# Alignment and feed-forward kernel on one core: the first backward rows padded in another place, the first late matrix and the last tile cut in two

**Profile.** The page is one execution under the profiler, slowest core; times in us unless marked ns, Lnnn a source line. Parts: engine busy times, 40 slices in busy tenths (PEclk is TensorE's granted clock), DMA queues, the critical chain, the costliest instruction groups (busy, mean ns, idle before and its releaser), DMA issues.

```text
span 1394.0 us, 20471 instructions
## 1 busy us (share of the span) xinstructions
PE 899.8 (65%) x4225; PEld 642.9 (46%) x4225; DVE 1270.1 (91%) x9593; ACT 593.7 (43%) x891; POOL 188.3 (14%) x222
## 2 busy tenths in 40 slices
PE   6979999736633333333012246456558899999998
PEld 5834343313211111323012235445446788888886
DVE  7989999999999999999999999999995887786673
ACT  4645554324223332111001167565761555565553
POOL 6200000000000000000000000110111344344332
PEclk9989999977866775555555567677678999999999
DMA  9459654545468887447201128968593010010000
GB/s 325 59 98 167 120 134 86 118 74 124 69 145 224 228 226 194 74 75 262 77 18 36 33 54 194 219 149 194 143 204 87 16 61 31 16 61 31 31 31 31
DMA packets 198814, 157.53 MB, mean 113 GB/s; under 512 B 149120, under 2 KB 154240, under 8 KB 195872
## 3 DMA queue, kind: packets, MB, share of 16 engines
q1 hardware_dynamic: 171568, 73.48, 25.4%
q0 software_dynamic: 7760, 40.39, 12.5%
q10 hardware_dynamic: 19360, 42.34, 9.2%
HBM read 80.84 MB, written 52.28 MB: 95 GB/s over the span
## 4 chain that ended last, share of the span: by engine, by line
DVE 69%; PE 23%; SPq 3%; POOL 2%; issue 1%; DMA 1%; ACT 1%; POOLq 0%; DVEq 0%; ACTq 0%
DVE rrow L1168 18%; PE ps L1049 18%; DVE reg_b L1205 15%; DVE reg_b L1209 11%; DVE rrow L1164 10%; DVE reg_b L1172 5%; DVE reg_b L1176 4%; DVE mrow L1161 4%; SPq L356 3%; PE ps L1031 2%; PE ps L1041 1%; PE ps L995 1%; PE ps L901 1%; DMA d_scratch<-reg_b 1%; DMA reg_b<-d_scratch 0%
## 5 line engine op out<-in xcount | busy, mean ns | idle before, releaser
L1205 DVE TENSOR_TENSOR_SCAN reg_b<-reg_b 128x33 fp8e4<-128x33 bf16 x1120 | 324.5, 290 | 1.9
L1168 DVE TENSOR_TENSOR_SCAN rrow<-mrow,rrow,reg_b 128x33 f32<-128x33 f32 x1120 | 319.8, 285 | 0.0
L913 PE MATMUL ps<-reg_a,reg_b 128*128 128x512 f32 x448 | 212.4, 618 | 15.7 <-ACT reg_b L640 14.9
L1161 DVE TENSOR_TENSOR mrow<-rrow 128x32 f32<-128x32 f32 x1120 | 215.6, 193 | 6.0 <-DMA reg_b<-d_scratch 4.9
L1209 DVE STREAM_SHUFFLE reg_b<-reg_b 128x1 bf16<-128x1 bf16 x1120 | 169.3, 151 | 0.0
L1164 DVE STREAM_SHUFFLE rrow<-rrow 128x1 f32<-128x1 f32 x1120 | 169.0, 151 | 0.0
L1007 PE MATMUL ps<-reg_b,identb 128*128 128x128 f16 (+1 forms) x18 | 5.0, 280 | 230.5 <-ACT reg_b L756 230.5
L913 PEld LDWEIGHTS ps<-reg_a,reg_b 128*128 128x128 f32 x448 | 83.3, 196 | 111.0 <-issue 95.1
L653 ACT ACTIVATE reg_b<-reg_b,magic 128x2048 bf16<-128x2048 f16 (+1 forms) x18 | 35.2, 1957 | 211.6 <-DVEq L1160 197.1
L1172 DVE TENSOR_TENSOR reg_b<-rrow 128x64 fp8e5<-128x64 f32 x560 | 113.0, 202 | 0.0
L1176 DVE TENSOR_TENSOR reg_b<-mrow,rrow 128x64 fp8e5<-128x64 f32 x560 | 112.9, 202 | 0.0
(11 more groups left out here) (159 smaller groups left out, 2176.3 us busy)
## 6 DMA issues: line engine op xcount, KB each, us to landing
reg_b<-in_ctx SPq DMA_DIRECT2D x16, 1024.0 KB, 9.2
d_scratch<-reg_b ACTq DMA_DIRECT2D x64, 256.0 KB, 4.7
part_scratch<-halves ACTq DMA_DIRECT2D x32, 512.0 KB, 5.8
slot<-part_scratch POOLq DMA_DIRECT2D x16, 1024.0 KB, 14.3
reg_b<-d_scratch SPq DMA_DIRECT2D x56, 256.0 KB, 7.4
reg_a<-etmp POOLq DMA_DIRECT2D x11, 1024.0 KB, 7.5
reg_a<-reg_b POOLq DMA_DIRECT2D x11, 1024.0 KB, 11.4
choice_scratch<-reg_b ACTq DMA_DIRECT2D x16, 528.0 KB, 5.6
```

What stands on the lines that cost most here:

```text
L913: pe.matmul(ps[q % 4][:, :], ctxT[n % 2][:, k, P * b:P * b + P], xnT[:, k, N * b + C * h:N * b + C * h + C], start=(k == 0), stop=False)
L1161: dve.tensor_tensor(mrow[:, r, 0:W], rrow[:, (r - 1) % RR, 1:W + 1], rrow[:, (r - 1) % RR, 0:W], ALU.min).then_inc(dve_step, 1)
L1168: dve.tensor_tensor_scan(rrow[:, r, 1:W + 2], mrow[:, r, :], dring[:, k % 2, t % TB, :], rrow[:, r, 0:1], ALU.min, ALU.add).then_inc(dve_s ...
L1205: dve.tensor_tensor_scan(ring_out[:, t % RING, 1:W + 2], choice[:, t % RING, :], ring[:, (t + 1) % RING, 1:W + 2], ring[:, (t + 1) % RING, ...
```

**Timings so far.**

| what | value |
|---|---|
| time, median of three runs | 1397.62 us |
| the profiled execution's own time | 1395.85 us |
| its span in the profile | 1394.0 us |
| VectorE busy | 1270.1 us, 91% of the span |
| TensorE busy | 899.8 us, 65% |
| ScalarE busy | 593.7 us, 43% |
| GpSimd busy | 188.3 us, 14% |
| share of the chain that ended last: VectorE, TensorE | 69%, 23% |
| GpSimd affine selects of bf16: 32 x 96, 12 x 512 | 365 ns, 624 to 631 ns |

**Reference program.**

```python
def align(small, large):                  # small = ctx, large = layernorm(x)
    D = pairwise_euclidean(small, large)
    R = dtw_cost(D)                       # R[i,j] = D[i,j] + min(R[i-1,j], R[i,j-1], R[i-1,j-1])
    i_idx, j_idx, valid = backtrack(R)    # the cheapest path from the last corner to the first
    return zeros.at[j_idx].add(small[i_idx] * valid)

x = x + vmap(align)(ctx, layernorm(x))
y = layernorm(x)
xr = mu_r * y + (1 - mu_r) * previous_token(y)
xk = mu_k * y + (1 - mu_k) * previous_token(y)
out = x + sigmoid(xr @ W_r.T) * (relu(xk @ W_k.T) ** 2 @ W_v.T)
```

**Patch.** The last block but one is padded by four selects on GpSimd as soon as it is mapped, and the first backward step that reads it waits for them. The last block is mapped and padded in two parts, its first 24 steps and its last 8. The first late matrix is built for 256 tokens, then for the next 256 behind the first layer norm. The second half of the first `xk_low` is made by VectorE in place of GpSimd. The last tile's value product goes into two banks, 256 columns each, and its output operations and stores follow by halves; the tile before it is stored by itself.

```diff
@@ -26,6 +26,8 @@
 NBLK = -(-NT // TB)
 LEN = [min(TB, NT - TB * k) for k in range(NBLK)]
 RING = 2 * TB
+
+TIP = 8
 RAW = 4
 RR = 8
 BIG = 1e30
@@ -60,6 +62,7 @@
 UNIT_AT = {STAGE_BLOCK[u // B] - 1 - u % B: u for u in range(EARLY)}
 BUILD_AFTER = {0: 1, 2: 2, 6: 3}
 EBANK = (2, 3, 6, 7)
+VALUES = ((7, 0, C),), ((7, 0, C // 2), (5, C // 2, C))
 
 
 def pair(buf, r, lo, hi):
@@ -242,6 +245,9 @@
         late_loaded = sem("late_loaded")
         fwd_block = sem("fwd_block")
         choice_mapped = sem("choice_mapped")
+        fwd_tip = sem("fwd_tip")
+        tip_below = sem("tip_below")
+        padded = sem("padded")
         choice_written = [sem("choice_written0"), sem("choice_written1")]
         choice_loaded = [sem("choice_loaded0"), sem("choice_loaded1")]
         halves_high = sem("halves_high")
@@ -438,10 +444,15 @@
                         sp.wait_ge(path_in_psum, stage)
                     for b in range(B if stage < len(STAGES) - 1 else B // 2):
                         sp.dma_start(cun[SEG * b:SEG * b + SEG], skewed(stage, b)).then_inc(cun_loaded, 16)
-            for g in range(FG):
+            for g in range(FG - 1):
                 sp.wait_ge(y_ready, FT * (g + 1))
                 sp.dma_start(out_h[g], acc[:, FT * g:FT * g + FT]).then_inc(y_written, 16)
-            sp.wait_ge(y_written, 16 * FG)
+
+            for q, lo, hi in ((0, 0, C), (1, 0, C // 2), (1, C // 2, C)):
+                n = NTILE - FT + q
+                sp.wait_ge(y_ready, n + 1 + (lo > 0))
+                sp.dma_start(out_h[FG - 1, :, q, lo:hi], acc[:, n, lo:hi]).then_inc(y_written, 16)
+            sp.wait_ge(y_written, 16 * (FG + 2))
 
         @block.gpsimd
         def _(pool):
@@ -531,6 +542,12 @@
                 pool.dma_start(parts[u % 2], part_scr[c:c + UC, :, b].rearrange("i p q c -> p i q c"))\
                   .then_inc(parts_loaded[u % 2], 16)
 
+
+            pool.wait_ge(choice_mapped, NBLK - 1)
+            for b in range(B):
+                q = choice[SEG * b:SEG * b + SEG, 0:TB, 0:W]
+                pool.affine_select(out=q, in_=q, compare_op=ALU.is_ge, fill=UP, base=SKEW * (SEG - 1) - 1,
+                                   pattern=[[-1, TB], [0, W]], channel_multiplier=-SKEW).then_inc(padded, 1)
             for a in range(4):
                 pool.wait_ge(halves_written[a], 16 * NIB)
             pool.wait_ge(fwd_block, NBLK + 1)
@@ -552,14 +569,14 @@
             load_parts(EARLY)
             load_parts(EARLY + 1)
 
-            def low_mix(g, m, dst):
-                for h in range(2):
+            def low_mix(g, m, dst, halves=range(2)):
+                for h in halves:
                     n = 4 * g + 2 * m + h
                     pool.wait_ge(mix_high, n + 1)
                     pool.tensor_tensor(dst[1][:, 2 * h:2 * h + 2], mix[:, 2 * h:2 * h + 2],
                                        dst[0][:, 2 * h:2 * h + 2].bitcast(FP32), ALU.subtract).then_inc(mix_split, 1)
 
-            low_mix(0, 0, xk)
+            low_mix(0, 0, xk, range(1))
             low_mix(0, 1, xr)
             for g in range(FG):
                 for h in range(2):
@@ -647,11 +664,19 @@
 
             def map_choices(k):
 
+                lo = 0
+                if k == NBLK - 1:
+                    lo = LEN[k] - TIP
+                    act.wait_ge(fwd_tip, 1)
+                    act.wait_ge(choice_written[k % 2], 16 * (k // 2))
+                    act.activation(choice[:, TB * (k % 2):TB * (k % 2) + lo, 0:W],
+                                   raw[:, TB * (k % RAW):TB * (k % RAW) + lo, :], ACT.Relu, bias=magic[:, 2:3],
+                                   scale=SPREAD).then_inc(tip_below, 1)
                 act.wait_ge(fwd_block, k + 2)
                 if k >= 2:
                     act.wait_ge(choice_written[k % 2], 16 * (k // 2))
-                act.activation(choice[:, TB * (k % 2):TB * (k % 2) + LEN[k], 0:W],
-                               raw[:, TB * (k % RAW):TB * (k % RAW) + LEN[k], :], ACT.Relu, bias=magic[:, 2:3],
+                act.activation(choice[:, TB * (k % 2) + lo:TB * (k % 2) + LEN[k], 0:W],
+                               raw[:, TB * (k % RAW) + lo:TB * (k % RAW) + LEN[k], :], ACT.Relu, bias=magic[:, 2:3],
                                scale=SPREAD).then_inc(choice_mapped, 1)
                 if k < NBLK - 2:
                     act.wait_ge(choice_mapped, k + 1)
@@ -1026,7 +1051,7 @@
                     j = P * (n % JT)
                     for i in range(UC):
 
-                        pe.wait_ge(late_pm_ready, UC * (b + (n >= 2 * FT)) + i + 1)
+                        pe.wait_ge(late_pm_ready, UC * (b + (n >= FT) + (n >= 2 * FT)) + i + 1)
                         for h in range(2):
                             last = pe.matmul(ps[n % 2][:, :], pm[u % 2][:, i, j:j + P], parts[u % 2][:, i, h],
                                              start=(i == 0 and h == 0), stop=(i == UC - 1 and h == 1))
@@ -1087,8 +1112,10 @@
                     pe.wait_ge(k_ready, 2 * (g + 1))
                     if n:
                         pe.wait_ge(rv_ready, n)
-                    product(ps[7][:, :], kact, lambda c: (every, c, slice(t, t + P)),
-                            wT, lambda c: (every, 2, c)).then_inc(v_in_psum, 1)
+
+                    for bank, lo, hi in VALUES[n == NTILE - 1]:
+                        product(ps[bank][:, lo:hi], kact, lambda c: (every, c, slice(t, t + P)),
+                                wT, lambda c: (every, 2, c, slice(lo, hi))).then_inc(v_in_psum, 1)
 
         @block.vector
         def _(dve):
@@ -1158,6 +1185,8 @@
                 if t % TB == 3:
 
                     dve.sem_inc(fwd_block, 1)
+                if t == NT - TIP + 3:
+                    dve.sem_inc(fwd_tip, 1)
                 dve.tensor_tensor(mrow[:, r, 0:W], rrow[:, (r - 1) % RR, 1:W + 1], rrow[:, (r - 1) % RR, 0:W],
                                   ALU.min).then_inc(dve_step, 1)
 
@@ -1179,11 +1208,14 @@
             dve.sem_inc(fwd_block, 1)
             dve.sem_clear(dve_step)
 
-            for a in range(2):
-                k = NBLK - 2 + a
-                rows = choice[:, TB * a:TB * a + LEN[k], 0:W]
-                dve.wait_ge(choice_mapped, k + 1)
-                dve.tensor_tensor(rows, rows, padm[:, TB * a:TB * a + LEN[k]].unsqueeze(2).broadcast_to([P, LEN[k], W]),
+            at = TB * ((NBLK - 1) % 2)
+            for lo, hi in ((0, LEN[-1] - TIP), (LEN[-1] - TIP, LEN[-1])):
+                rows = choice[:, at + lo:at + hi, 0:W]
+                if lo:
+                    dve.wait_ge(choice_mapped, NBLK)
+                else:
+                    dve.wait_ge(tip_below, 1)
+                dve.tensor_tensor(rows, rows, padm[:, TB + lo:TB + hi].unsqueeze(2).broadcast_to([P, hi - lo, W]),
                                   ALU.max).then_inc(dve_step, 1)
             dve.wait_ge(dve_step, 2)
             dve.wait_ge(zero_ready, 2)
@@ -1199,6 +1231,8 @@
                     if k < NBLK - 2:
                         dve.wait_ge(choice_loaded[k % 2], 16 * ((NBLK - 1 - k) // 2))
                     dve.sem_inc(bwd_block, 1)
+                if t == TB * (NBLK - 1) - 1:
+                    dve.wait_ge(padded, B)
                 if t % TB == TB - 1 and k < NBLK - 2:
 
                     dve.wait_ge(hist_ready, NBLK - 2 - k)
@@ -1291,16 +1325,22 @@
 
             def output(n):
                 dve.wait_ge(sig_ready, n + 1)
-                dve.wait_ge(v_in_psum, n + 1)
-                dve.tensor_tensor(sig[n % 2], ps[7][:, :], sig[n % 2], ALU.mult).then_inc(rv_ready, 1)
-                dve.wait_ge(rv_ready, n + 1)
-                dve.tensor_tensor(acc[:, n], acc[:, n], sig[n % 2], ALU.add).then_inc(y_ready, 1)
-
-            build(0, 0, 2 * FW)
+                for q, (bank, lo, hi) in enumerate(VALUES[n == NTILE - 1]):
+                    dve.wait_ge(v_in_psum, n + q + 1)
+                    dve.tensor_tensor(sig[n % 2][:, lo:hi], ps[bank][:, lo:hi], sig[n % 2][:, lo:hi],
+                                      ALU.mult).then_inc(rv_ready, 1)
+                    dve.wait_ge(rv_ready, n + q + 1)
+                    dve.tensor_tensor(acc[:, n, lo:hi], acc[:, n, lo:hi], sig[n % 2][:, lo:hi], ALU.add).then_inc(y_ready, 1)
+
+            build(0, 0, FW)
             mid(0)
             mid_norm(0)
             border(0)
+            build(0, FW, 2 * FW)
             token_shift(0, 0)
+
+            dve.wait_ge(mix_high, 2)
+            dve.tensor_tensor(xk[1][:, 2:4], mix[:, 2:4], xk[0][:, 2:4].bitcast(FP32), ALU.subtract).then_inc(mix_split, 1)
             token_shift(0, 1)
             border(1)
             mid(1)
```

**Effect.** Change in run time: +0.46%.

The changed kernel took 1403.18 us, the median of five runs (1401.75 to 1405.3), against 1397.62 us before (1395.47 to 1399.19). The ratio is 1.0046 with a 95% interval of 1.0033 to 1.0058, so it became slower by 4.6 to 8.1 us. The profiled execution took 1401.75 us, its span is 1399.9 us; before they were 1395.85 and 1394.0.

The account below looks back on a forecast made before the run. At three places VectorE, or what it feeds, was taken to be what the rest waits for. Gains of 2.2 + 1.15 + 1.0 + 1.3 = 5.65 us take 1397.6 to 1392.0 us, range 1389.8 to 1395.2.

Parts of the forecast that it names:

- That price of nothing: Forward steps: 2048 padding elements move to four GpSimd selects beside them, done by about 669, with no cost to the steps.
- its rival: Forward steps: selects take 5 us each, 20 us stretch the steps by half, costing 10 us; 1402 us; slower had chance 0.03.
- The length of a select: GpSimd selects beside the forward steps: estimated 1.6 us each, from the short selects in the table.
- The turn: Between last forward operation and first backward scan: 3.8 us pass, VectorE's padding shrinks, about 1.6 stay and 2.2 us go.
- The start of the late stage: Before the first late product: 1.15 us gained on the first matrix and about 1.0 us on the low parts.
- The first matrix: Late stage's start: 256 columns take near 1.35 us in place of 2.5, second half fits VectorE's wait; 1.15 us gained.
- VectorE's low part: Late stage's start: VectorE makes one low part beside GpSimd's in about 0.65 us; first product about 1.0 us sooner.
- The end: After the last product: VectorE needs 0.75 us, last store of 128 KB saves some 0.8 us; together 1.3 us gained.

Follow-up runs that it names:

- the change at the turn alone: Kernel before plus only the four GpSimd selects and the last block's map in two parts, late stage as before: 1403.97 us, ratio 1.0043.

**Why the prediction was wrong.**

The forecast was 1392.0 us, with 1389.8 to 1395.2 as the range. The change made the kernel slower: 1403.18 against 1397.62 us.

**The main cause.** The prediction moved 2048 elements of padding to GpSimd beside VectorE's forward steps and priced that at nothing. The four selects last 2.4 us each, and each of them held one two-input instruction of VectorE from its start to its own end: 2.33 us for a minimum that takes 0.19 alone, 2.42 for a scan that takes 0.29. Two forward steps took 9.66 us in place of 1.10. Those steps are the chain that sets the end, so 8.6 us were lost. That price of nothing is the step that failed. With the pad back on VectorE and all else of the change kept, the kernel took 1394.47 us, 0.9977 of before. With the change at the turn alone it took 1403.97 us, 1.0043 of before. With one select over all partitions in place of four it took 1394.41 us, and one instruction was stretched. With four memsets in place of the selects, 7.2 us that read nothing, it took 1394.85 us and no step was stretched.

The Trainium skill has this on its page "SBUF — State Buffer", section "Who interferes with whom": a VectorE instruction with two SBUF inputs contends with a GpSimd instruction that reads SBUF, not with one that only writes it. These traces agree: 2.33 us beside a select, 0.19 us beside a memset. The same section of the Trainium skill calls the ports that the two engines share an exclusive lock. The halts agree with that too: 2.33 us are the select's remaining time, not a slower minimum. Whether the shuffle, with its single input, would be held is not shown: beside the selects it starts only within 0.05 us of the end of one, and keeps its 0.14 or 0.15 us.

**What the profile of before held.** The trace of the kernel before shows the same halt twice. A tensor-scalar operation of 512 columns takes 0.48 us with GpSimd idle and 1.38 us beside one of GpSimd's subtractions, and it ends 0.28 us behind it:

```profile
1084.37 0.48 DVE L1242 TENSOR_SCALAR work<-iota,path 128x512 bf16<-128x512 f32 x1
1085.03 1.74 POOL L568 TENSOR_TENSOR kact_low<-reg_b,kact_high 128x512 fp32r<-128x512 f32 x1 [4.08 <-ACT kact_high L848]
1085.67 1.38 DVE L1242 TENSOR_SCALAR work<-iota,path 128x512 bf16<-128x512 f32 x1
```

And twelve copies of 4 columns take 1.24 to 1.31 us each (minimum, median and maximum in ns):

```profile
L1273 DVE COPY reg_b<-reg_b x12: 1244/1302/1310, 1078.5 to 1353.7; 128x4 f32<-128x4 f32 x12
```

Each of them starts 0.02 to 0.08 us behind the start of a GpSimd subtraction of about 1.3 us and ends within 0.05 us of its end. The copy reads one tensor, and the tensor-scalar operation one tensor and one number for each partition, so the halt isn't confined to instructions that read two tensors. The prediction used such a clash only in its rival, with a flat "by half". That rival, selects of 5 us that stretch the steps and a time of 1402 us, came within 1.2 us of the measured time and had a chance of 0.03 with all others of its side. That closeness is luck: its two numbers were off in opposite directions, since the selects lasted 9.5 us in all and not 20, and they stopped the steps almost wholly and not by half.

**The length of a select.** Estimated were 1.6 us for 2048 elements, drawn from two short selects of different kinds. Measured were 2.36. With the 0.63 us for 512 elements that is 1.13 ns an element. With 1.6 us each the halts would have cost about 5.5 us (an estimate: four times 1.6 less the 0.2 us of progress beside each), against a forecast gain of 5.65. So the halt alone takes the gain away, and the longer selects make the loss.

**The turn.** 2.2 us were forecast and 2.13 us measured: 1.67 us in place of 3.80. This step was right. The pads of 768 and 256 elements took 0.96 and 0.42 us, where 2048 took 2.30: 1.05 ns an element and 0.15 us for each instruction fit all three.

**The start of the late stage.** 1.15 and 1.0 us were forecast, 1.0 us came in all (14.4 us from the copy of the path to the first product, before 15.4). The first matrix gave 0.8 us, since 256 columns took 0.84 us a pair and not half of 1.24. Of that 0.5 us was given back: the second half, 1.8 us, was taken to fit a gap that was 1.46 us long, and it delayed the token shift. VectorE's low part gave 0.7 us of its 1.0: it took 1.00 us and not 0.65. It started at 1082.01, GpSimd's half ended at 1082.45, and 0.56 us behind that VectorE was done. That fits the same clash, since both read two tiles on chip; no run tried this one alone.

**The end.** 1.3 us were forecast. The last output operations became 0.5 us shorter (0.88 in place of 1.41) and the store with what follows 1.0 us; the stretch from the first product to the end shrank by 1.6 us. That term was right to 0.3 us.

**The balance.** 8.6 - 2.1 - 1.0 - 1.6 makes 3.9 us slower, while the medians differ by 5.6 and the interval says 4.6 to 8.1. In the two traces, whose spans are 5.9 us apart, the rest lies outside the places that were changed: the first forward step comes 2.6 us later, the backward steps and what follows up to the late stage are 0.9 us shorter, and the forward part differs by another 0.3. The later start is one wait, VectorE's for ScalarE's `sd` in the first layer norm, 3.2 us against 0.5; in six traces, whose code up to there does the same, it takes anything from 0.5 to 3.2, so it reads as scatter. It was not shown that it explains the medians. Against the kernel with the pad back on VectorE, the changed one is 8.7 us slower by the medians, where the halts and the turn account for 8.6 - 2.3 = 6.3; these last 2 us stay open.

**What to carry to other kernels.**

Work moved to an idle engine is free only if it shares nothing with the chain. Before padding, selecting or subtracting on GpSimd beside a VectorE recurrence, ask what each side reads on chip: beside steps of two-input instructions the selects cost 8.6 of their 9.5 us here, and memsets cost nothing. One input on VectorE's side is no safe sign, as the copies of 4 columns that took 1.3 us show. A search of the trace for VectorE instructions much longer than others of their size finds such halts before anything is moved. A short pad between two phases, 2.3 us on VectorE itself, was cheaper than the 8.6 us lost beside four selects. A single select over 128 partitions lost a quarter of that, 2.2 us, and so was no better than the pad on VectorE (1394.41 and 1394.47 us). As it ran it leaves out the right pad for three of the four batches, so a version that can be used would still have to be found.

**What the runs showed of the hardware.**

A select on GpSimd took 2.36 us on 32 partitions and 2.40 us on 128, for the same 2048 bf16 elements a partition. Between two selects VectorE got through the held instruction, and then it was held again at its next or next but one two-input instruction: four selects stretched exactly four instructions, in the order minimum, scan, minimum, scan, in both kernels that have them. An instruction that has begun is not held: a comparison of two rows started 0.08 us before the third select and ran on beside it, in its usual 0.20 us. In the kernel before, GpSimd seems to have been held in its turn: a subtraction of 512 columns, 1.28 us in the median of its line, took 1.74 us where it started 0.14 us behind a VectorE operation of 0.75 us that reads two tensors. The profile counts held time as busy: between 660 and 675 us VectorE is busy for 14.97 us with 58 instructions in the changed kernel and for 15.00 us with 138 in the kernel before.
